# Attention rows that begin with three of four chunks projected, and a ranking product moved ahead of the first expert pass

## The chip, the cores and the metric

The kernel runs on one core of one Trainium2 chip. The metric is the device time of one execution in microseconds. Before the change three runs took 663.25, 667.98 and 668.09 us, a median of 667.98 us. The profiler recorded a separate execution of 672.11 us.

## The reference, cut to what matters

A macaron block: half a mixture-of-experts feed-forward, a causal attention, and again half a feed-forward, each with a residual add and a layer normalisation (without weights) ahead of it.

```python
x = x + 0.5 * ffn(layernorm(x))      # x: (4, 1024, 128) fp32
x = x + attn(layernorm(x))           # one head, d = 128, causal
x = x + 0.5 * ffn(layernorm(x))
# ffn: logits = x @ expert_sel.T (64 experts); the top 4 by sigmoid are the gates
#      out = sum over those 4 of (relu(x @ keys[e]) * gate) @ values[e]
# attn: Q, K, V = x @ W.T + b; softmax(causal(Q @ K.T / sqrt(128))) @ V
```

## The kernel before, in words

**Data.** The 4096 tokens are 32 tiles of 128 rows, in two halves of 16 tiles (HT). A half is four chunks of 4 tiles (CH), and two batch rows of the attention; a batch row is two chunks (BC), 8 tiles (BT). The residual stays on the chip in `res`, the normalised rows in `xln`.

**Order of the work.** Each feed-forward handles each half as one pass: routes 0 and 1 are the first feed-forward of the two halves, routes 2 and 3 the second. The program of TensorE (PE) shows the order: `route_blocks`, `route(1)`, `experts(0)`, `experts(1)`, `attend(0)`, `route(2)`, `attend(1)`, `route(3)`, `experts(2)`, `experts(3)`, and the final joins. `attend(0)` and `attend(1)` are called pair 0 and pair 1 below. VectorE (DVE) and ScalarE (ACT) have programs of the same order. Every engine works its own program in order, and semaphores join them. SP issues the plain loads and stores.

**Tokens to experts and back.** A route ranks the tokens of a half by expert, and its results are row numbers (`pos`). GpSimd (POOL) sends the normalised tokens to the sorted buffer in device memory, 64 indirect DMAs for a half (L555). It fetches the results with 64 more (L572, `gather`) into `yg`, a ring of 8 tiles. POOL does these strictly one after another: scatter 1, gather 0, gather 1, scatter 2, scatter 3, gather 2. DVE adds two gathered tiles to `res` at a time: `combine_pair`, 8 operations (L1675). In `experts(1)` it does so every fourth group, in line with the copying of expert keys to `wk` (L1700) that the next groups need.

**An expert pass** takes groups of 512 slots: PE transposes (L776), ACT copies (L1146), PE multiplies by the keys (L789), ACT takes relu (L1152), PE multiplies by the values (L800), ACT copies to `yout` (L1160), SP stores. In pass 0 four more matmuls of 512 columns stand in the third of the last 20 groups: `rank_first` (L755, L757), the ranks of the first half's tokens. They need `x_diag`, which DVE builds in the same stretch (L1528).

**Attention of a pair.** Each of the 4 chunks needs its statistics (DVE, `spread`, L1277 to L1289), the inverse deviation (ACT, `inverse_spread`, L1010 and L1012), the shift (DVE, L1293), the normalised rows (ACT, `normalise`, L1017), a transpose (PE, L611), a copy to `nT` (ACT, L1025), the products for Q, K and V (PE, `project`, L904 to L907), and their copies with bias (ACT, L1184 and L1187; DVE, L1768, `values_out`). Then 16 rows j = 0 to 15 follow, row j over j % 8 + 1 blocks of keys. For each: scores (PE, L931 and L934), maximum (DVE, `largest`, L1806), exponentials (ACT, L1219), transposes (PE, L944), copy (ACT, L1230), weighted values (PE, L954), and the add to `res` (DVE, L1850 and L1853). Scores are issued two rows ahead. `between(j)` is what DVE does for the other half inside pair 0: it combines tile pairs of gather 1, by a bound that grows with j.

**Places.** In pair 1 DVE also turns the second part of route 2's ranks into row numbers (`slots_of(0, slice(CH, HT))`), without which POOL can send only the first 16 of the 64 indirect DMAs of scatter 2. SP loads the input of `experts(2)` once scatter 2 has landed.

## Time and profile before

| What | Value |
|---|---|
| runs | 663.25, 667.98, 668.09 us, median 667.98 |
| profiled execution | 672.11 us, its span 670.4 us, mean granted TensorE clock 0.926 |
| busy | PE 570.3 us (85%), POOL 423.7 (63%), DVE 386.1 (58%), ACT 364.1 (54%) |
| chain that ended last | PE 56%, POOL 13%, DVE 10%, issue 9%, DMA 8%, ACT 4% |
| stretches | `experts(0)` from 100.8 us, `experts(1)` from 189.1, `attend(0)` from 268.7, its rows from 293.9 to 350.7, `attend(1)` from 371.5, its rows from 392.7 to 442.1, `experts(2)` from 457.2, `experts(3)` from 551.0, joins from 637.4 |

Times are microseconds from the start of the span. In a row of the trace's timeline stand the start, the length, engine, line, operation, what it writes and reads, the number of instructions merged in the row, and in brackets the idle time of the engine ahead of it with what ended it. A chain's share says what the end waited for; an engine's busy time off that chain can cost nothing.

### The profile page before, as it was taken

What the parts mean: (1) busy time and instruction counts of PE and PEld (TensorE: products, weight loads), DVE (VectorE), ACT (ScalarE), POOL (GpSimd) and SP (SyncE); (2) the same over time, 40 slices, a digit from 0 to 9 for tenths busy, and PEclk for the clock granted to TensorE, in tenths of its full rate; (3) what the DMA queues carried; (4) which work ended last, traced back from release to release, by engine and by line L of the source; (5) the groups of instructions that cost most, each with busy time, mean ns of one, the idle gap of its engine ahead of it and who ended that gap; (6) DMA issues with size and microseconds to landing.
All of it is one profiled execution on the core that took longest, in us unless ns stands there. A gap on an engine that the chain in (4) does not pass through costs nothing.

```text
span 670.4 us, 15657 instructions
## 1 busy us (share of the span) xinstructions
PE 570.3 (85%) x4257; PEld 510.9 (76%) x4258; DVE 386.1 (58%) x1843; ACT 364.1 (54%) x744; POOL 423.7 (63%) x462
## 2 busy tenths in 40 slices
PE   3699719999989998488895599978999999999697
PEld 2698609999979898356673367767998989999596
DVE  7776562238723554646578945677457453556662
ACT  5275305676757675554652555554755557766400
POOL 3065467777327777677763677774777736777662
PEclk9998957999999998697995799977989999999889
DMA  8999967898778885211211111115877657999794
GB/s 317 397 403 340 380 243 229 280 290 257 229 230 285 278 274 186 83 52 51 56 48 28 41 51 56 52 53 184 279 240 231 209 176 229 275 285 266 208 348 153
DMA packets 86714, 138.67 MB, mean 207 GB/s; under 512 B 12288, under 2 KB 48128, under 8 KB 83456
## 3 DMA queue, kind: packets, MB, share of 16 engines
q1 hardware_dynamic: 70320, 98.85, 44.2%
q0 software_dynamic: 15616, 38.04, 18.4%
q10 hardware_dynamic: 720, 1.08, 0.4%
q8 instruction: 28, 0.46, 0.3%
q14 instruction: 30, 0.25, 0.1%
HBM read 65.31 MB, written 72.61 MB: 206 GB/s over the span
## 4 chain that ended last, share of the span: by engine, by line
PE 56%; POOL 13%; DVE 10%; issue 9%; DMA 8%; ACT 4%; SPq 0%; DVEq 0%; ACTq 0%; POOLq 0%
PE bank L789 14%; PE bank L800 13%; POOL yg L572 12%; PE bank L776 7%; PE bank L877 4%; DMA sorted_in<-yg,work 4%; PE bank L931 3%; PE bank L954 3%; DVE res L1675 2%; PE bank L623 2%; PE bank L944 2%; PE bank L744 2%; DMA xin<-sorted_in 1%; DVE stats L1289 1%; PE bank L611 1%
## 5 line engine op out<-in xcount | busy, mean ns | idle before, releaser
L572 POOL DMA_INDIRECT yg<-sorted_out,pos x192 | 183.7, 957 | 95.4 <-issue 95.4
L555 POOL DMA_INDIRECT sorted_in<-xln,pos x192 | 187.1, 974 | 81.5 <-issue 57.3
L1700 DVE COPY wk<-keys_sb 128x128 f32 x528 | 89.8, 251 | 114.9 <-PE bank L789 102.3
L789 PE MATMUL bank<-sxT,wk 128*128 128x128 f32 x1056 | 144.6, 281 | 5.0 <-issue 3.9
L800 PE MATMUL bank<-vals_sb,hT 128*128 x1056 | 141.2, 278 | 0.0
L789 PEld LDWEIGHTS bank<-sxT,wk 128*128 128x128 f32 x1056 | 132.6, 197 | 7.4 <-issue 5.5
L800 PEld LDWEIGHTS bank<-vals_sb,hT 128*128 128x128 f32 x1056 | 130.0, 194 | 0.5
L1160 ACT COPY yout<-bank 128x512 f32<-128x512 f32 x132 | 77.4, 586 | 52.2 <-PE bank L800 33.1
L1146 ACT COPY sxT<-bank 128x512 f32<-128x512 f32 x132 | 77.9, 590 | 44.0 <-PE bank L776 41.7
L1152 ACT ACTIVATE hT<-bank 128x512 f32<-128x512 f32 x132 | 79.1, 599 | 37.5 <-PE bank L789 36.8
L776 PE MATMUL bank<-ident,xin 128*128 128x128 f32 x528 | 83.2, 282 | 16.4 <-DMA xin<-sorted_in 15.2
L1675 DVE SCALAR_TENSOR_TENSOR res<-yg,gate,res (+1 forms) x192 | 53.3, 348 | 48.8 <-DMA yg<-sorted_out,pos 48.8
L776 PEld LDWEIGHTS bank<-ident,xin 128*128 128x128 f32 x528 | 63.7, 145 | 21.3 <-issue 17.3
L541 POOL DMA_INDIRECT sorted_in<-yg,work x32 | 32.1, 1002 | 50.4 <-ACT yg L1137 44.2
L611 PE MATMUL bank<-ident,xln 128*128 128x128 f32 x96 | 19.4, 339 | 30.0 <-ACT xln L1017 14.4
L931 PE MATMUL bank<-work 128*128 128x512 f32 (+3 forms) x96 | 37.6, 504 | 3.4 <-DVE xin L1768 1.8
L611 PEld LDWEIGHTS bank<-ident,xln 128*128 128x128 f32 x96 | 13.6, 175 | 32.7 <-ACT xln L1017 17.2
L954 PE MATMUL bank<-xin,work 128*128 128x128 f32 x288 | 37.8, 278 | 0.0
L1230 ACT COPY work<-bank 128x128 f32<-128x128 f32 (+7 forms) x32 | 20.4, 636 | 31.9 <-PE bank L944 31.9
L954 PEld LDWEIGHTS bank<-xin,work 128*128 128x128 f32 x288 | 35.2, 195 | 0.0
L1017 ACT ACTIVATE xln<-res,shift,rstd 128x128 f32<-128x128 f32 x76 | 31.4, 486 | 4.8 <-DVE shift L1293 4.8
L1806 DVE TENSOR_REDUCE nmax<-bank 128x1 f32<-128x128 f32 (+7 forms) x32 | 24.1, 753 | 12.6 <-PE bank L934 12.6
(220 smaller groups left out, 757.4 us busy)
## 6 DMA issues: line engine op xcount, KB each, us to landing
xin<-sorted_in SPq DMA_DIRECT2D x132, 256.0 KB
sorted_out<-yout SPq DMA_DIRECT2D x128, 256.0 KB
sorted_in<-work SPq DMA_DIRECT2D x17, 1024.0 KB, 14.8
keys_sb<-in_L_ffn_keys_dram SPq DMA_DIRECT2D x4, 1024.0 KB, 42.4
vals_sb<-in_L_ffn_values_dram SPq DMA_DIRECT2D x4, 1024.0 KB, 42.6
sorted_in<-xln,pos POOLq DMA_INDIRECT x192, 2.2
yg<-sorted_out,pos POOLq DMA_INDIRECT x192
res<-in_L_attn_x_dram SPq DMA_DIRECT2D x8, 256.0 KB, 9.9
```

Of the source, the lines that this page charges most:

```text
L555: nc.gpsimd.indirect_dma_start(out=Xs[h], out_offset=bass.IndirectOffsetOnAxis(ap=pos[:, t, k:k + 1], axis=0), in_=xln[:, t, :], in_offset ...
L572: nc.gpsimd.indirect_dma_start(out=yg[:, m % YR, k, :], out_offset=None, in_=Ys[h], in_offset=bass.IndirectOffsetOnAxis(ap=pos[:, h * HT + ...
L776: last = nc.tensor.transpose(bank01[:, s, q * P:(q + 1) * P], xin[:, u, q, :], ident[:, :])
L789: last = nc.tensor.matmul(bank23[:, s, q * P:(q + 1) * P], wk[:, u, q, :], sxT[:, s, q * P:(q + 1) * P], start=True, stop=True)
L800: last = nc.tensor.matmul(bank45[:, s, q * D:(q + 1) * D], hT[:, s, q * P:(q + 1) * P], vals_sb[:, bass.ds(e, 1), :].rearrange("p o d -> p ...
L931: last = nc.tensor.matmul(score_bank[j % 2][:, c, 0:n], QT[:, row, i * P:(i + 1) * P], KT[:, row, c * 512:c * 512 + n], start=True, stop=n ...
L954: last = nc.tensor.matmul(bank23[:, j % 2, 0:D], PT[:, j % 2, n * P:(n + 1) * P], V[:, row, n, :], start=(n == 0), stop=(n == i))
L1146: nc.scalar.copy(sxT[:, u % 2, :], bank01[:, u % 2, :]).then_inc(sxT_ready, 1)
L1152: nc.scalar.activation(hT[:, (u + 1) % 2, :], bank23[:, (u + 1) % 2, :], ACT.Relu).then_inc(h_ready, 1)
L1160: nc.scalar.copy(yout[:, u % 2, :, :].rearrange("p q d -> p (q d)"), bank45[:, u % 2, :]).then_inc(y_ready, 1)
L1675: ins = nc.vector.scalar_tensor_tensor(tile_of(res, at), row, gate[:, bass.ds(at, 1), k:k + 1].rearrange("p o d -> p (o d)"), tile_of(res, ...
L1700: last = nc.vector.tensor_copy(wk[:, s, q, :], keys_sb[:, bass.ds(e, 1), :].rearrange("p o d -> p (o d)"))
```

## The change

Four things change.

1. `rank_first` moves on PE from inside `experts(0)` to ahead of it, and the two DVE operations that build `x_diag` move to the start of `route(1)` (`first_bases`).
2. In both pairs the rows of attention begin when three chunks are projected. The fourth chunk (`final`) is transposed at the end of row 1 and projected at the head of row 2 (`LAST_AT`), into banks that the early rows do not use, and the scores of row 4 wait for it.
3. DVE normalises all four chunks of pair 0 and the fourth of pair 1 (`normalise_chunk`), where ACT did. Chunks 0 to 2 of pair 0 get their statistics, and chunks 0 and 1 their normalised rows, within the last three groups of `experts(1)`.
4. In pair 0 the combines of gather 1 begin at row 3 and not ahead of the rows; in pair 1 `slots_of(0, slice(CH, HT))` stands behind the first two `largest` and not ahead of them.

```diff
@@ PE
-                    if r == 0 and g >= NGR[r] - UNROLLED[r]:
-                        rank_first(g - (NGR[r] - UNROLLED[r]))
...
-                for c in range(2 * BC + 1):
-                    if c < 2 * BC:
-                        turn_chunk(base + c, bank01[:, c % 2, :], pair * HT + c * CH)
-                    if c >= 1:
-                        project(c - 1)
+                turn(0)
+                for c in range(1, final):
+                    turn(c)
+                    project(c - 1)
+                project(final - 1)
...
-                    if j == 0:
-                        pe.wait_ge(q_ready, 2 * BC * (pair + 1))
-                        pe.wait_ge(k_ready, 2 * BC * (pair + 1))
-                        pe.wait_ge(v_ready, 2 * BC * (pair + 1))
+                    if j in (0, LAST_AT + 2):
+                        upto_c = 2 * BC * pair + (final if j == 0 else 2 * BC)
+                        pe.wait_ge(q_ready, upto_c)
+                        pe.wait_ge(k_ready, upto_c)
+                        pe.wait_ge(v_ready, upto_c)
...
                 for j in range(2 * BT):
+                    if j == LAST_AT:
+                        project(final)
...
                     weigh(j)
+                    if j == LAST_AT - 1:
+                        turn(final)
...
             route(1)
+            rank_first()
             experts(0)
@@ ACT
                     if r == 1 and g == NG - 2:
                         inverse_spread(ATT_BASE[0], 0)
-                        act.wait_ge(x_mm, 2 * HT)
-                        normalise(ATT_BASE[0], 0, 0)
+                        inverse_spread(ATT_BASE[0] + 1, 1)
+                    elif r == 1 and g == NG - 1:
+                        inverse_spread(ATT_BASE[0] + 2, 0)
...
                 probs_out(0)
+                spread_of(final)
                 for j in range(2 * BT):
+                    if j == LAST_AT:
+                        project_out(final)
...
+                    if j == LAST_AT - 1:
+                        turned_of(final)
@@ DVE
+            def normalise_chunk(pair, c):
+                shifts(ATT_BASE[pair] + c, c % 2)
+                dve.wait_ge(shift_ready, ATT_BASE[pair] + c + 1)
+                for q in range(CH):
+                    last = nc.vector.tensor_scalar(xln[:, pair * HT + c * CH + q, :], res[:, pair * HT + c * CH + q, :],
+                                                   rstd[:, c % 2, q:q + 1], shift[:, c % 2, q:q + 1], ALU.mult, ALU.add)
+                last.then_inc(normed, 1)
...
+                if r == 1:
+                    first_bases()
...
+                    if r == 1 and g == NG - 1:
+                        dve.wait_ge(x_mm, 2 * HT)
+                        normalise_chunk(0, 0)
+                        attend_spread(0, 2)
+                        normalise_chunk(0, 1)
                     step(g, N0[r] + g, g)
-                    if r == 1 and g == NG - 2:
+                    if r == 1 and g == NG - 3:
                         attend_spread(0, 0)
+                        attend_spread(0, 1)
...
+                    normalise_chunk(0, final - 1)
+                    for c in range(final - 1):
+                        values_out(c)
+                    dve.wait_ge(combined, HT - LAG)
+                    spread_rows(final % 2, final * CH, range(CH - LAG))
+                    for t in range(HT - LAG, HT, 2):
+                        combine_pair(t, t)
+                    values_out(final - 1)
+                    dve.wait_ge(combined, HT)
+                    spread(ATT_BASE[0] + final, final % 2, final * CH, first=CH - LAG)
...
                 largest(0)
                 largest(1)
+                normalise_chunk(pair, final)
+                if pair == 1:
+                    dve.wait_ge(ranks_out, HALVES + pair)
+                    slots_of(0, slice(CH, HT))
                 for j in range(2 * BT):
                     z = pair * 2 * BT + j
+                    if j == LAST_AT:
+                        values_out(final)
...
-            attend(0, lambda j: combine_next(min(4 + j // 3 * 2, YR)))
+            attend(0, lambda j: combine_next(min(j // 3 * 2, YR)))
```

Two places in the order of the instructions. The first is PE in a pair, around the early rows. Before, four projections (L904, L905, L907) stand ahead of the first scores (L931), and rows 1 to 4 run on without them:

```order
L934 MATMUL bank<-later,ident_b 128x128
L944 MATMUL bank<-ident,work 128x128 x3
L954 MATMUL bank<-xin,work 128x128 x2
L931 MATMUL bank<-work 128x512
L931 MATMUL bank<-work 128x128
```

With the change (lines counted in the new file, where the scores are L935):

```order
L938 MATMUL bank<-later,ident_b 128x128
L948 MATMUL bank<-ident,work 128x128 x3
L958 MATMUL bank<-xin,work 128x128 x2
L612 MATMUL bank<-ident,xln 128x128 x4
L904 MATMUL bank<-nT,wT 128x512
L905 MATMUL bank<-nT,wT 128x512
L907 MATMUL bank<-wT,nT 128x128 x4
L935 MATMUL bank<-work 128x512
L935 MATMUL bank<-work 128x128
```

The last chunk's transposes and projection have moved between the weighted values of row 1 and the scores of row 4.

The second is DVE in pair 1, from the last value copies to row 0. Before, the places (`pos`) stand first:

```order
L1341 SCALAR_TENSOR_TENSOR pos<-slot_tile,rank 128x48
L1768 TENSOR_TENSOR xin<-bank,bv_r 128x512 x3
L1806 TENSOR_REDUCE nmax<-bank 128x1 x3
L1850 RECIPROCAL rinv<-rowsum 128x1
L1853 SCALAR_TENSOR_TENSOR res<-bank,rinv,res 128x128
```

With the change (the maxima are L1816 here):

```order
L1331 TENSOR_SCALAR xln<-res,rstd,shift 128x128 x4
L1339 MAX slot<-prod 128x8 x12
L1341 TENSOR_SCALAR slot_i<-slot 128x48
L1342 TENSOR_SCALAR rank<-slot 128x48
L1344 TENSOR_SCALAR slot_tile<-slot_i 128x48
L1347 SCALAR_TENSOR_TENSOR pos<-slot_tile,rank 128x48
L1816 TENSOR_REDUCE nmax<-bank 128x1
L1866 RECIPROCAL rinv<-rowsum 128x1
```

The normalisation of the last chunk and the places have moved between the maxima of rows 0 and 1 and the maximum of row 2.

## Rows read from the trace of the kernel before

**Rows 1.** Timeline of PE in pass 0, around the four matmuls
```profile
147.76 1.06 PE L800 MATMUL bank<-vals_sb,hT 128*128 x8
...
151.39 0.66 PE L776 MATMUL bank<-ident,xin 128*128 128x128 f32 x4
```

**Rows 2.** Timeline, start of pass 0, start of gather 0
```profile
100.81 1.09 PE L776 MATMUL bank<-ident,xin 128*128 128x128 f32 x4 [11.57 <-DMA xin<-sorted_in]
...
195.23 0.99 POOL L572 DMA_INDIRECT yg<-sorted_out,pos  x1 [21.02 <-issue]
```

**Rows 3.** One line's instructions on DVE: durations min/median/max in ns
```profile
L1528 DVE TENSOR_TENSOR work<-ident,work x1: 1216/1216/1216, 137.7 to 137.7; 64x1024 f32<-64x1024 f32 x1
...
L1354 DVE TENSOR_SCALAR xln<-res,rstd,shift x4: 341/418/497, 353.0 to 444.5; 128x128 f32<-128x128 f32 x4
```

**Rows 4.** Timeline, end of pass 1 and start of pair 0
```profile
268.22 2.19 DVE L1675 SCALAR_TENSOR_TENSOR res<-yg,gate,res 128x128 f32<-128x128 f32 x8 [4.72 <-DMA yg<-sorted_out,pos]
...
268.50 0.21 ACT L1012 ACTIVATE rstd<-lnv 128x4 f32<-128x4 f32 x1
...
277.73 1.91 PE L904 MATMUL bank<-nT,wT 128*128 128x512 f32 x2
...
281.14 1.28 PE L907 MATMUL bank<-wT,nT 128*128 128x128 f32 x8
...
284.36 1.10 PE L904 MATMUL bank<-nT,wT 128*128 128x512 f32 x2
...
286.15 1.05 PE L907 MATMUL bank<-wT,nT 128*128 128x128 f32 x8
```

**Rows 5.** Timeline, rows 0 to 4 of pair 0
```profile
294.41 0.29 DVE L1806 TENSOR_REDUCE nmax<-bank 128x1 f32<-128x128 f32 x1 [0.70 <-PE bank L934]
...
300.81 2.19 DVE L1675 SCALAR_TENSOR_TENSOR res<-yg,gate,res 128x128 f32<-128x128 f32 x8 [3.44 <-DMA yg<-sorted_out,pos]
...
304.47 1.11 PE L944 MATMUL bank<-ident,work 128*128 128x128 f32 x4 [4.61 <-ACT work L1219]
...
310.57 1.67 PE L931 MATMUL bank<-work 128*128 128x512 f32 x4
```

**Rows 6.** Windows: stretch, length, busy (instructions), granted clock, DMA; PE's, then DVE's
```profile
304.40:309.10 4.70, 4.63 (x15) 0.52 0.21 56
...
261.68:263.51 1.83, 1.70 (x11) 1.00 0.52 160
```

**Rows 7.** Timeline of DVE after row 9 of pair 0
```profile
331.89 0.83 DVE L1806 TENSOR_REDUCE nmax<-bank 128x1 f32<-128x640 f32 x1 [1.55 <-PE bank L934]
```

**Rows 8.** Timeline, pair 1 ahead of its rows, and POOL's scatter 2
```profile
371.54 0.99 POOL L555 DMA_INDIRECT sorted_in<-xln,pos  x1 [11.73 <-DVE pos L1341]
...
382.80 2.09 DVE L1333 MAX8 slot<-prod 128x8 f32<-128x64 f32 x12
...
385.49 0.27 DVE L1341 SCALAR_TENSOR_TENSOR pos<-slot_tile,rank 128x48 uint32<-128x48 int32 x1
...
385.91 0.66 PE L611 MATMUL bank<-ident,xln 128*128 128x128 f32 x4 [3.27 <-ACT xln L1017]
```

**Rows 9.** The page's groups: count, busy us, mean ns, idle before
```profile
L555 POOL DMA_INDIRECT sorted_in<-xln,pos x192 | 187.1, 974 | 81.5 <-issue 57.3
```

**Rows 10.** Timeline, rows 0 to 6 of pair 1
```profile
393.21 0.29 DVE L1806 TENSOR_REDUCE nmax<-bank 128x1 f32<-128x128 f32 x1 [0.70 <-PE bank L934]
...
395.12 0.56 DVE L1806 TENSOR_REDUCE nmax<-bank 128x1 f32<-128x384 f32 x1 [0.94 <-PE bank L934]
...
397.35 1.25 PE L931 MATMUL bank<-work 128*128 128x512 f32 x4
...
402.40 1.67 PE L931 MATMUL bank<-work 128*128 128x512 f32 x4
```

**Rows 11.** Timeline, the start of `experts(2)`
```profile
453.55 8.86 SPq L446 DMA_DIRECT2D xin<-sorted_in  x7
...
457.18 1.97 PE L776 MATMUL bank<-ident,xin 128*128 128x128 f32 x8
```

More of the change, by code:

```diff
@@ L70, in moe_attention_macaron_kernel @@
     PLACED_BEFORE = [2, 0, 4, 6]
+    LAST_AT = 2
     ROUTE_BASE = [0, RC, 2 * RC + 2 * BC, 3 * RC + 4 * BC]
@@ L746, in rows_of, with rank_first @@
                 last.then_inc(x_mm, 1)
-            def rank_first(k):
-                if k == 2:
-                    pe.wait_ge(owner_ready, HALVES)
-                    pe.wait_ge(x_diag_ready, 1)
-                    th = HT // 2
-                    for j in range(2):
-                        ts = slice(j * th, (j + 1) * th)
-                        nc.tensor.matmul(bank67[:, j, :].rearrange("p (t e) -> p t e", e=E), before[:, :], mask_x[:, ts, 0, :],
-                                         start=True, stop=False)
-                        last = nc.tensor.matmul(bank67[:, j, :], ones_x[0:E, :], x_diag[:, ts, :].rearrange("p t e -> p (t e)"),
-                                                start=False, stop=True)
-                    last.then_inc(x_base_mm, 1)
+            def rank_first():
+                pe.wait_ge(owner_ready, HALVES)
+                pe.wait_ge(x_diag_ready, 1)
+                th = HT // 2
+                for j in range(2):
+                    ts = slice(j * th, (j + 1) * th)
+                    nc.tensor.matmul(bank67[:, j, :].rearrange("p (t e) -> p t e", e=E), before[:, :], mask_x[:, ts, 0, :],
+                                     start=True, stop=False)
+                    last = nc.tensor.matmul(bank67[:, j, :], ones_x[0:E, :], x_diag[:, ts, :].rearrange("p t e -> p (t e)"),
+                                            start=False, stop=True)
+                last.then_inc(x_base_mm, 1)
             owner_regs = [pe.alloc_register(f"pe_owner{q}") for q in range(SG)]
@@ L909, in project, with turn @@
                     last.then_inc(chunk_mm, 1)
-                for c in range(2 * BC + 1):
-                    if c < 2 * BC:
-                        turn_chunk(base + c, bank01[:, c % 2, :], pair * HT + c * CH)
-                    if c >= 1:
-                        project(c - 1)
+                def turn(c):
+                    turn_chunk(base + c, bank01[:, c % 2, :], pair * HT + c * CH)
+                turn(0)
[3 more added lines that the diff above has]
+                project(final - 1)
                 score_bank = (bank45, bank67)
@@ L1025, in copy_turned @@
                 nc.scalar.copy(nT[:, c, :], place).then_inc(nT_ready, 1)
-            def norm_steps(base, chunks, tile0, after=None, once=None, ahead=False):
-                def turned_out(c):
-                    copy_turned(base + c, c % 2, bank01[:, c % 2, :])
-                    if after is not None:
-                        after(c)
-                for c in range(chunks + 2):
-                    if c < chunks and (c > 0 or not ahead):
-                        inverse_spread(base + c, c % 2)
-                    if 0 <= c - 1 < chunks and (c > 1 or not ahead):
-                        normalise(base + c - 1, (c - 1) % 2, tile0 + (c - 1) * CH)
-                    if c == 1 and once is not None:
-                        once()
-                    if c >= 2:
-                        turned_out(c - 2)
             def route_part(r, c, part):
@@ L1181, in project_out @@
                     row, half = c // BC, c % BC
-                    to_q, to_k = place[c % 2]
+                    to_q, to_k = place[c % 2] if c < final else (bank45[:, 1, :], bank67[:, 1, :])
                     act.wait_ge(q_mm, n + 1)
@@ L1522, in position, with first_bases @@
                 nc.vector.tensor_tensor(x_pos[0:XH, t, :], x_pos_place(t), x_dump_p[0:XH, t, :], ALU.add).then_inc(x_pos_ready, 1)
-            def plan_first(k):
-                if k == 0:
-                    me.did(nc.vector.tensor_tensor(x_base, x_base, x_cnt, ALU.add))
-                    me.wait()
-                    nc.vector.tensor_tensor(x_diag, ident[0:E, 0:E].unsqueeze(1).to_broadcast([E, HT, E]),
-                                            x_base[0:E, :].unsqueeze(2).to_broadcast([E, HT, E]), ALU.mult).then_inc(x_diag_ready, 1)
-                elif k == 4:
+            def first_bases():
+                me.did(nc.vector.tensor_tensor(x_base, x_base, x_cnt, ALU.add))
+                me.wait()
+                nc.vector.tensor_tensor(x_diag, ident[0:E, 0:E].unsqueeze(1).to_broadcast([E, HT, E]),
+                                        x_base[0:E, :].unsqueeze(2).to_broadcast([E, HT, E]), ALU.mult).then_inc(x_diag_ready, 1)
+            def plan_first(k):
+                if k == 4:
                     dve.wait_ge(x_base_mm, 1)
@@ L1795, in attend @@
                     combine_next(4 * CH)
-                    attend_spread(pair, 3)
-                    shifts(ATT_BASE[pair] + 3, 1)
-                    dve.wait_ge(ranks_out, HALVES + pair)
-                    slots_of(0, slice(CH, HT))
-                    for c in range(1, 2 * BC):
+                    attend_spread(pair, final)
+                    for c in range(1, final):
                         values_out(c)
+                    dve.wait_ge(scattered[1], 16 * TOP * HT)
                 def largest(j):
```

40 lines of the change are left out of this document (16 added, 24 removed).

## The prediction

> **What bounds the kernel now.** I read the chain on the profile's page first: 56% PE, 13% POOL. The chain view in order of time then says which stretch is whose: pass 0 is PE's; from 195.2 us POOL's gathers carry the chain through pass 1 [rows 2]; from row 6 of pair 0 on it is PE, DVE and ACT in turn, up to `experts(2)`, and almost only PE after that. So a microsecond counts in full if it is taken from PE in pass 0, from the latency of a pair, or from the routes between.
>
> In pair 0 two things are to be seen. PE stands still between pass 1 and the first transposes, since ACT waits for a shift that DVE can only give after a combine, and that combine waited 4.72 us, until 268.22, for its gather [rows 4]. And after row 0 DVE waits 3.44 us for gathered tiles, PE 4.61 us behind it; PE then runs at a granted clock of 0.52, the 1.2 GHz level, for 4.7 us [rows 5, 6]. Pair 1 has neither: its rows are the clean measure [rows 10]. `experts(2)` has two gates that open almost together: route 3's products, and the input, loaded at 453.55 once scatter 2 has landed [rows 11].
>
> **The change, part by part.** Negative is faster.
>
> 1. *Ranking products.* They hold PE from the end of the values product (147.76 + 1.06) to 151.39 [rows 1]: **-2.6**. In their new place PE is idle for 11.57 us in any case, and waits for the input by DMA [rows 2]; four matmuls that took 2.6 us at the full clock fit even at half of it, and nothing but `experts(0)` queues behind them. `x_diag` costs DVE 1.2 us and its input 0.2 [rows 3] at the head of route 1. Behind it are the places of scatter 1, so POOL starts and ends that scatter 1.4 us later; but POOL then idled 21.02 us before gather 0 [rows 2]. Nothing. Gather 0 starts when pass 0 is stored, so it moves forward with PE.
>
> 2. *Start of pair 0.* I walk it in the old times. A chunk's statistics take DVE 1.83 [rows 6]; two now stand in free time before 266. ACT has chunk 0's deviation at 268.7 [rows 4]. A normalisation on DVE is one shift and four operations of 0.42 that overlap to 0.3 each: 1.4 [rows 3]. Chunk 0 is then normal at 270.1, chunk 2 has its statistics at 272.0, chunk 1 is normal at 273.4, the combine (2.19) ends at 275.6, chunk 2 is normal at 277.0. PE transposes chunk 1 until 274.6 and projects chunk 0. Before, that took 4.69 at the lower clock (277.73 to 282.42) and 2.84 at the full one (284.36 to 287.20) [rows 4]; I take 4.69 once, since gaps remain, and get 279.3, then 282.8 with the transpose and 285.6. DVE copies a value chunk (0.7), takes two tiles' statistics (0.5), combines (2.2), copies again (0.7) and ends the statistics (1.4): the first maximum comes at 288.4, not at 294.41 [rows 5]: **-6.0**, bounds -4.5 and -7.5 (first projection at the full clock). Gather 0's last tiles have landed by then. ACT's last `yout` copy no longer waits, so gather 1 starts some 1.4 sooner, which nobody needs.
>
> 3. *The gather that row 0 waited for.* From the first maximum to the scores of row 6 pair 0 takes 16.16 (294.41 to 310.57) and pair 1 takes 9.19 (393.21 to 402.40) [rows 5, 10]. The combine of tiles 2 and 3 moves to row 6, when they have long landed: **-7.0**.
>
> 4. *Chunk 3 inside pair 0's rows.* Let L be the first maximum. In the clean pair the maximum of row 2 is at L+1.9 and row 4's scores at L+4.1 [rows 10]. Now ACT's deviation comes after the first probabilities, at L+2.3, and DVE's normalisation ends at L+3.7, so row 2's maximum is at L+3.8. Its exponentials, transposes and copy end 2.5 later, ACT's exponentials of row 3 at L+7.2, its copy to `nT` at L+7.8. Only then can PE project (2.84), and the scores of row 4 wait for the value copy (0.7): L+11.5. **+7.4**, bounds +3.5 (PE's own work, if its waits lie in idle time) and +8.5.
>
> 5. *Combines at rows 9 and 12.* Two of 2.19 [rows 4] are new in that part. After row 9 DVE waited only 1.55 for PE [rows 7], and logits queue behind the combine: I take 1.8 and 0.9, **+2.7**, bounds 0 and 4.4.
>
> 6. *Start of pair 1.* PE waits 3.27 for chunk 3's rows before it may project chunk 2 [rows 8]. Now chunk 2 starts at 382.64 and ends at 385.5; with the value copy and the first scores the first maximum is at 386.8 and not at 393.21 [rows 10]: **-6.4**, bounds -5 and -7.
>
> 7. *Chunk 3 and the places in pair 1.* As in step 4, +7.4. But `slots_of` now also stands between the normalisation and row 2's maximum: 382.80 to 385.76 is 2.96 [rows 8]. **+10.3**, bounds +6.5 and +11.5. The places themselves come at 393.5 and not at 385.8. POOL's transfers take 0.97 and 0.30 between them (57.3 over 192) [rows 9], so its first 16 are sent by 391.8 (from 371.54 [rows 8]), and then stands some 2.4 us. Scatter 2 gates `experts(2)`'s input, but the products' path is later still, so this is covered.
>
> 8. *Clock.* In step 7 PE is idle from about 390 to 395. An idle of 4.61 put it at the 1.2 GHz level for 4.7 us [rows 5, 6], which costs half of that, 2.3. Part of it falls on waits: **+2.0**, bounds 0 and +4.6. The Trainium skill, in "TensorE: Matmul & The Clock Gate", Part 1, says that for modelling the warm-up penalty is under 1% of a typical span. Left out by that rule the sum would be 2.0 lower; the windows row speaks for keeping it.
>
> The passes 1, 2 and 3 and the end only shift. Sum: -2.6 - 6.0 - 7.0 + 7.4 + 2.7 - 6.4 + 10.3 + 2.0 = **+0.4**. On the profiled execution's 672.1 that is 672.5. That execution lies 4.1 above the median of 667.98, and a difference carries over: **668.4 us**. Pair 0 gains 2.9 by this, pair 1 loses 5.9, pass 0 gives 2.6.
>
> **The rivals.**
>
> *A. The rows absorb the fourth chunk (faster).* For it: PE was idle in pair 0 by waits, and step 4's chain of DVE, PE, ACT, PE is my walk, not a row. Then step 4 is +3.5, step 5 +1, and pair 1 is -6.4 + 6.5 = +0.1 with no clock loss. Now POOL's late places gate: +2.4 in place of +0.1. Sum: -2.6 - 6.0 - 7.0 + 3.5 + 1.0 + 2.4 = -8.7, so **659.3**. Against it: each engine works in order, and row 2's maximum stands behind the normalisation in both pairs. A rule of the Trainium skill bears here ("SBUF — State Buffer", section "SBUF: two separate sides"): a VectorE operation in a two-port mode locks GpSimd out of the port that its DMA descriptors go through. By it the four normalisations in pair 1 would add up to 1.7 to POOL's delay, 661.0 in this case. POOL's transfers ran beside much DVE work of that kind and took 0.97 in the mean [rows 9], so I add nothing.
>
> *B. The lower clock and the combines decide (slower).* Mechanism: PE waits in the early rows of both pairs, about 2 us before row 2's transposes and 1 us before the projection, and the clock falls in pair 0 too. Price: +2.3 there, +4.6 in place of 2.0 in pair 1, and the combines in full, 4.4 for 2.7: 0.4 + 2.3 + 2.6 + 1.7 = +7.0, so **675.0**. It decides once the level is still low when row 4's scores run. For it: one gap of 4.61 sufficed. Against it: gaps in pair 0 are half as long.
>
> *C. The ranking products' removal gives nothing,* if stores or loads limit pass 0 at that place: the page shows the DMA engines busy there. The sum is then +3.0, **671.0**. Against it: groups behind the four matmuls run at PE's pace. It lies in the main range.
>
> **The numbers.** The forecast, C included, has 0.58, with a range of its own of 663 to 673 from the bounds of steps 2, 4, 5 and 8. A has 0.27: my longest terms are walks, and errors in them would mostly be work that overlaps more than I allow. B has 0.15. 1% is 6.7 us, about what a measurement of this kernel can tell from no change (its three runs spread over 4.8). Faster by over 1%, below 661.3: most of A, 0.26. Slower, above 674.7: part of B and a little of the forecast's edge, 0.12. Within: 0.62. The range for 8 in 10 takes in A's centre and most of B: 658 to 675.
>
> **What would show it.** In the changed profile: no L755 or L757 group between the L800 groups of pass 0, and these groups' time 2.6 shorter (step 1); the first maximum of pair 0 some 19.7 us after pass 1's last product, where it was 25.7 (step 2); no wait of a combine for a DMA inside pair 0's rows (step 3); 11.5 us from first maximum to row 4's scores in pair 0 and 14.4 in pair 1 (steps 4, 7), with PE idle over 4 us before row 2's transposes in pair 1 and then a clock near 0.5 (step 8); a gap of 2.4 in scatter 2 after its 16th transfer (step 7). If the two stretches are near 8 us, A is right. If pass 1 itself changes length, which I hold fixed because POOL's gathers pace it, the sum is wrong in a place that I did not price.

## The result, and the profile after

The change makes the kernel slightly faster: 662.71 us median (659.24 to 666.26, 19 runs) against 666.98 us (661.28 to 669.83, 19 runs), a ratio of 0.9949 with an interval of 0.993 to 0.9967. That is 3.4 us by the ratio, where the forecast was a loss of 0.4 us. The time moved the other way than forecast, and by more than the measurement is uncertain. Every ratio here and below leaves out runs in a slower state of the chip, of which there was one, among the 12 of kernel 1.

The two profiled executions differ by more. That of before took 672.11 us, 5.1 above the median of those 19 runs; that of after took 663.98, 1.3 above its own. So of the 8.1 us between the two spans (670.4 and 662.3) less than half is the change's, and the excess must be looked for in stages that vary from run to run.

The page of after: PE's total is the same as before, and the chain that ended last shows POOL only 5% where it had 13%.

```profile
span 662.3 us, 15662 instructions
...
PE 570.8 (86%) x4257; PEld 507.5 (77%) x4258; DVE 392.3 (59%) x1863; ACT 358.0 (54%) x724; POOL 427.0 (64%) x462
...
PE 65%; DVE 11%; DMA 8%; issue 6%; POOL 5%; ACT 5%; SPq 0%; ACTq 0%; DVEq 0%; POOLq 0%
```

The start of pair 0, from the timeline of after (columns as in the rows of before: start, length, engine, line, operation, tiles, idle ahead of it). Gather 0's first fetch is at 190.24. Pass 1's last product ends at 262.15. The combine at 266.31 has no wait in front of it, where [rows 4] shows 4.72 us. The first maximum follows at 280.38, 18.2 us behind the last product; it was 25.7 [rows 5], since before pass 1 ended at 268.69:

```profile
266.59 2.10 PE L800 MATMUL bank<-vals_sb,hT 128*128 x16
```

And after:

```profile
190.24 0.99 POOL L573 DMA_INDIRECT yg<-sorted_out,pos  x1 [14.47 <-issue]
...
260.05 2.10 PE L800 MATMUL bank<-vals_sb,hT 128*128 x16
...
262.46 1.11 DVE L1331 TENSOR_SCALAR xln<-res,rstd,shift 128x128 f32<-128x128 f32 x4
...
266.31 2.18 DVE L1684 SCALAR_TENSOR_TENSOR res<-yg,gate,res 128x128 f32<-128x128 f32 x8
...
267.36 1.92 PE L904 MATMUL bank<-nT,wT 128*128 128x512 f32 x2
...
276.95 1.05 PE L907 MATMUL bank<-wT,nT 128*128 128x128 f32 x8
...
280.38 0.62 DVE L1816 TENSOR_REDUCE nmax<-bank 128x1 f32<-128x128 f32 x2
```

Chunk 3 inside pair 0's rows, same timeline. The normalisation stands ahead of row 2's maximum, as step 4 walked it; the copy to `nT` comes at L+6.1 (L is the first maximum), the projection at L+6.7, row 4's scores at L+10.6. The last thing that they waited for was DVE's value copy.

```profile
282.51 1.12 DVE L1331 TENSOR_SCALAR xln<-res,rstd,shift 128x128 f32<-128x128 f32 x4
...
283.54 0.55 DVE L1816 TENSOR_REDUCE nmax<-bank 128x1 f32<-128x384 f32 x1
...
286.49 0.59 ACT L1034 COPY nT<-bank 128x512 f32<-128x512 f32 x1
...
287.12 1.12 PE L904 MATMUL bank<-nT,wT 128*128 128x512 f32 x2 [0.84 <-ACT nT L1034]
...
290.99 1.32 PE L935 MATMUL bank<-work 128*128 128x512 f32 x4 [0.99 <-DVE xin L1784]
```

The same stretch in pair 1. The places (MAX8 and what follows) stand between the normalisation and row 2's maximum; POOL stood 2.39 us until they were there. PE stood 4.09 us until row 2's maximum had come and ACT had made its exponentials. Row 4's scores come at L+16.3, where they came at L+4.1 [rows 10].

```profile
376.01 0.29 DVE L1816 TENSOR_REDUCE nmax<-bank 128x1 f32<-128x128 f32 x1 [0.77 <-PE bank L938]
...
379.88 1.57 DVE L1339 MAX8 slot<-prod 128x8 f32<-128x64 f32 x9
...
382.14 0.55 DVE L1816 TENSOR_REDUCE nmax<-bank 128x1 f32<-128x384 f32 x1
...
382.50 0.96 POOL L556 DMA_INDIRECT sorted_in<-xln,pos  x1 [2.39 <-DVE pos L1347]
...
383.45 0.55 PE L948 MATMUL bank<-ident,work 128*128 128x128 f32 x3 [4.09 <-ACT work L1212]
...
385.81 2.07 PE L904 MATMUL bank<-nT,wT 128*128 128x512 f32 x2 [0.68 <-ACT nT L1034]
...
392.28 1.32 PE L935 MATMUL bank<-work 128*128 128x512 f32 x4 [0.99 <-DVE xin L1784]
```

Windows of after: the first projection of pair 0, chunk 3's projection in pair 1, and the rows behind it. The columns are the stretch, its length, the busy time of PE, PEld, DVE, ACT and POOL, the granted clock, the DMA share and GB/s. The first two ran at the 1.2 GHz level, after PE had stood idle for 2.14 us and for 4.09 us.

```profile
266.40:272.10 5.70, 5.65 (x16) 3.59 (x17) 3.28 (x13) 1.96 (x3) 4.49 (x4) 0.52 0.17 46
...
385.81:391.30 5.49, 5.48 (x12) 3.11 (x12) 0.00 (x0) 1.37 (x2) 4.00 (x5) 0.50 0.14 48
392.28:412.00 19.72, 19.23 (x134) 15.51 (x135) 9.68 (x33) 10.68 (x24) 14.84 (x17) 1.00 0.16 54
```

The lengths of the stages, read between such rows in every kernel that ran (us; L is a pair's first maximum, "row 15" is the end of the last addition to `res` of a pair, "experts(2)" its first transposes; kernels 1 to 10 are those of the experiments). Gather 0 starts within the passes, so the first two columns overlap:

| kernel | passes 0, 1 | gather 0's start to L | L to row 15 | to pair 1's L | L to row 15, pair 1 | to experts(2) |
|---|---|---|---|---|---|---|
| before | 167.9 | 99.2 | 56.2 | 42.6 | 48.9 | 15.1 |
| the change | 162.8 | 90.1 | 57.7 | 37.9 | 61.0 | 14.1 |
| 1 products only | 161.5 | 98.9 | 56.1 | 42.6 | 48.9 | 15.2 |
| 2 bound only | 164.3 | 98.6 | 53.1 | 42.4 | 49.1 | 15.2 |
| 3 pair 1 as before | 162.4 | 90.1 | 57.9 | 43.2 | 48.8 | 15.1 |
| 4 places ahead of the rows | 161.6 | 90.2 | 57.8 | 37.7 | 55.6 | 14.7 |
| 5 products and bound | 161.7 | 98.9 | 51.4 | 42.6 | 50.5 | 14.4 |
| 6 four chunks ahead | 164.0 | 99.9 | 51.2 | 42.6 | 48.9 | 17.5 |
| 7 old bound | 162.2 | 91.1 | 68.3 | 42.5 | 49.1 | 15.2 |
| 8 split waits | 162.1 | 89.2 | 56.8 | 38.0 | 53.5 | 15.4 |
| 9 transposes early | 161.2 | 90.1 | 55.0 | 37.9 | 54.6 | 14.4 |
| 10 both | 161.3 | 90.5 | 54.8 | 37.8 | 54.2 | 14.7 |

The passes' column shows where most of the excess lies: the profile of before is 3.6 us longer there than that of kernel 2, which has the same passes.

### The profile page after: what moved, and what is told of

It reads as the page before. It is cut to its first block, busy times and chain, and to the rows that moved or that the text cites. A ratio compares the mean times of both kernels' runs of the same rounds, so it can differ in the third digit from the quotient of the medians.

```text
span 662.3 us, 15662 instructions
## 1 busy us (share of the span) xinstructions
PE 570.8 (86%) x4257; PEld 507.5 (77%) x4258; DVE 392.3 (59%) x1863; ACT 358.0 (54%) x724; POOL 427.0 (64%) x462
## 4 chain that ended last, share of the span: by engine, by line
PE 65%; DVE 11%; DMA 8%; issue 6%; POOL 5%; ACT 5%; SPq 0%; ACTq 0%; DVEq 0%; POOLq 0%
PE bank L789 18%; PE bank L800 16%; PE bank L776 8%; POOL yg L573 4%; PE bank L875 4%; DMA sorted_in<-yg,work 4%; PE bank L935 2%; DVE res L1684 2%; PE bank L958 2%; PE bank L745 2%; DMA xin<-sorted_in 2%; PE bank L624 2%; PE bank L948 1%; DMA sorted_out<-yout 1%; PE bank L904 1%
## 5 line engine op out<-in xcount | busy, mean ns | idle before, releaser
L573 POOL DMA_INDIRECT yg<-sorted_out,pos x192 | 186.1, 969 | 87.1 <-issue 85.9
L1709 DVE COPY wk<-keys_sb 128x128 f32 x528 | 91.2, 253 | 115.1 <-PE bank L789 95.7
L789 PEld LDWEIGHTS bank<-sxT,wk 128*128 128x128 f32 x1056 | 131.2, 195 | 7.9 <-ACT sxT L1136 5.9
L1150 ACT COPY yout<-bank 128x512 f32<-128x512 f32 x132 | 77.4, 586 | 51.2 <-PE bank L800 36.3
L935 PE MATMUL bank<-work 128*128 128x512 f32 (+3 forms) x96 | 36.8, 494 | 7.2 <-DVE xin L1784 4.2
L948 PE MATMUL bank<-ident,work 128*128 128x128 f32 x144 | 21.7, 278 | 12.1 <-ACT work L1212 12.1
L745 PE MATMUL bank<-xln,work 128*112 128x128 f32 x192 | 29.8, 308 | 2.4 <-ACT yg L1127 2.4
## 6 DMA issues: line engine op xcount, KB each, us to landing
sorted_in<-work SPq DMA_DIRECT2D x17, 1024.0 KB, 14.4
```

The lines of the kernel that those rows point to most:

```text
L573: nc.gpsimd.indirect_dma_start(out=yg[:, m % YR, k, :], out_offset=None, in_=Ys[h], in_offset=bass.IndirectOffsetOnAxis(ap=pos[:, h * HT + ...
L789: last = nc.tensor.matmul(bank23[:, s, q * P:(q + 1) * P], wk[:, u, q, :], sxT[:, s, q * P:(q + 1) * P], start=True, stop=True)
L935: last = nc.tensor.matmul(score_bank[j % 2][:, c, 0:n], QT[:, row, i * P:(i + 1) * P], KT[:, row, c * 512:c * 512 + n], start=True, stop=n ...
L1150: nc.scalar.copy(yout[:, u % 2, :, :].rearrange("p q d -> p (q d)"), bank45[:, u % 2, :]).then_inc(y_ready, 1)
L1709: last = nc.vector.tensor_copy(wk[:, s, q, :], keys_sb[:, bass.ds(e, 1), :].rearrange("p o d -> p (o d)"))
```

## The experiments

In their expectations P stands for the prediction's own prices. M is a reading made after the result was known: the early start gives 8 us and chunk 3 in the rows costs 5. Ratios are to the kernel before, run beside it on the same chip; differences in us are ratios times 667, the median of before.

**1. The ranking products alone.** Before, with `rank_first()` ahead of `experts(0)` and `first_bases` at the head of `route(1)`, as in the diff of the change.

> The kernel before with the first part of the change alone: the four ranking matmuls ahead of the first expert pass, x_diag built in route 1. Theory P (the sizes of the prediction): 2.6 us faster than before, ratio 0.996, and PE goes without the gap between the values products. Theory Q (the passes gave more than priced, since from the first transposes to the end of pass 1 the profile of the change is 5.1 us shorter, 162.8 for 167.9): 5 us faster, ratio 0.9925. Theory R (loads and stores pace pass 0 anyway): no difference.

Measured: 665.6 us, 12 runs, 0.9967 (0.9933 to 1.0001), so -2.2. Step 1 stands, though the interval touches 1 and rival C is not excluded by this run alone. The table supports the step: the passes take 161.2 to 164.0 us in the ten kernels with the products moved, and 164.3 and 167.9 in the two without.

**2. The combines' bound alone.**

```diff
-            attend(0, lambda j: combine_next(min(4 + j // 3 * 2, YR)))
+            attend(0, lambda j: combine_next(min(j // 3 * 2, YR)))
```

> The kernel before with only the bound of the combines in pair 0 changed, so that tiles of gather 1 are combined after rows 3, 6, 9 and 12 and none ahead of row 3. Theory P: minus 7.0 for the gather that row 0 waited for, plus 2.7 for combines after rows 9 and 12, so 4.3 us faster, ratio 0.9935, no wait of a combine for a DMA inside the rows. Rival: the wait moves to a later combine or to POOL through its ring of 8 tiles, and nothing is gained.

Measured: 661.99 us, 12 runs, 0.9937 (0.9909 to 0.9966), so -4.2. Steps 3 and 5 gave -4.3 together. In the trace no combine inside pair 0's rows waits for a DMA, in this kernel or in the change.

**3. Pair 1 as before.** The change, with `final` equal to 4 in pair 1 and the old order of its DVE part.

```diff
-                final = 2 * BC - 1
+                final = 2 * BC - 1 if pair == 0 else 2 * BC
...
-                    if j == LAST_AT:
+                    if pair == 0 and j == LAST_AT:
```

> The change without its part in pair 1: there all four chunks are projected ahead of the rows, ScalarE normalises, and the places stand where they stood. Theory P: pair 1's part costs 5.9 us, so this is about 5.9 faster than the change; beside before it is 9 to 10 us faster, ratio 0.985 to 0.987. Rival: what pair 1 loses is hidden behind scatter 2 or given back in route 3, and this equals the change, ratio 0.995.

Measured: 656.92 us, 5 runs, 0.9861 (0.982 to 0.9901). The whole change ran at 0.9949, so pair 1's part costs 5.9 us of 667, with some 2.9 either way by the two intervals. That is the forecast's sum for steps 6 to 8, so the error is not to be found there. The change would be better without this part.

**4. The places ahead of the rows in pair 1.**

```diff
+                    dve.wait_ge(ranks_out, HALVES + pair)
+                    slots_of(0, slice(CH, HT))
                     for c in range(1, final):
                         values_out(c)
...
                 normalise_chunk(pair, final)
-                if pair == 1:
-                    dve.wait_ge(ranks_out, HALVES + pair)
-                    slots_of(0, slice(CH, HT))
```

> The change with the places of pair 1 (slots_of for tiles 4 to 15) moved ahead of the value copies of chunks 1 and 2, where VectorE waited 2.3 and 1.9 us for PE. Theory P: the 3.0 us ahead of row 2's maximum go, the 4.1 us idle of PE before row 2's transposes shrinks to about 1.2, and the clock stays at the 2.4 GHz level: 5 us faster than the change, ratio to before about 0.987; from first maximum to row 4's scores in pair 1 about 10.6 us as in pair 0, for 16.3. Rival: only the 3.0 go, the clock falls anyway: ratio 0.990. Rival: PE's time there is hidden: no gain over the change.

Measured: 657.22 us, 6 runs, 0.9883 (0.9843 to 0.9922), 4.4 us better than the change. The interval holds both 0.987 and the first rival's 0.990; the trace decides. In the table pair 1's rows are 5.4 us shorter. About half of that is DVE's 2.8 us for the places. The rest is the slow clock: PE now stands only 1.33 us there, its granted clock from 376 to 386 is 1.00, and the projection gets the 2.6 us back.

**5. Products and bound together.** The edits of 1 and 2. With 1 to 3 measured, what is left of pair 0 is the early start and chunk 3 in the rows (steps 2 and 4); this kernel is their base.

> The kernel before with two parts of the change: the ranking products moved and the combines' bound lowered; both pairs otherwise as before. Of the two theories on pair 0, both put this kernel near 0.990 of before (-2.2 or -2.6 for the products, -4.3 for the bound). It is the base for what is left of pair 0, the early start and chunk 3 inside the rows together. Theory P (the prediction's prices, -6.0 and +7.4): the kernel with the whole of the change but pair 1's part, which ran at 0.986, should then be 1.4 us SLOWER than this one, so this one would be at 0.984. Theory M (early start -8, chunk 3 in the rows +5, as the stretches of the profiles read): that kernel is about 3 us faster than this one, so this one is at 0.990. Rival N: the two parts do not add, since a combine that no longer waits in the rows waits ahead of them: then 0.993 or more.

Measured: 660.49 us, 6 runs, 0.9912 (0.988 to 0.9944). Kernel 3 is 0.9861, so steps 2 and 4 together give -3.4 us. P said +1.4, M -3. The two intervals together leave some 3.5 us either way, so the ratios favour M without proving it, and the traces have to say where the difference is. Rival N's 0.993 is inside the interval too, but the rows are 4.6 us shorter than in kernel 1 and nothing ahead of them is longer, as the next rows show. First fetch of gather 0, combine ahead of the rows, first maximum, in kernel 5:

```profile
190.61 0.99 POOL L572 DMA_INDIRECT yg<-sorted_out,pos  x1 [14.99 <-issue]
...
263.91 2.19 DVE L1676 SCALAR_TENSOR_TENSOR res<-yg,gate,res 128x128 f32<-128x128 f32 x8 [5.40 <-DMA yg<-sorted_out,pos]
...
289.49 0.29 DVE L1807 TENSOR_REDUCE nmax<-bank 128x1 f32<-128x128 f32 x1 [0.70 <-PE bank L931]
```

And in kernel 1:

```profile
188.66 0.99 POOL L572 DMA_INDIRECT yg<-sorted_out,pos  x1 [13.66 <-issue]
...
261.88 2.19 DVE L1676 SCALAR_TENSOR_TENSOR res<-yg,gate,res 128x128 f32<-128x128 f32 x8 [3.59 <-DMA yg<-sorted_out,pos]
...
287.52 0.29 DVE L1807 TENSOR_REDUCE nmax<-bank 128x1 f32<-128x128 f32 x1 [0.70 <-PE bank L931]
```

From gather 0's first fetch to the first maximum it is 98.9 us in both, though pass 1's last product ends 1.2 sooner by that measure in kernel 5, and the combine waits 1.8 longer. In all four kernels with the old start (before, 1, 2, 5) that distance is 98.6 to 99.2, while the distance from pass 1's last product runs from 25.7 to 27.3. So in these four profiles the old start hung on POOL's gather. With the new start of three chunks the distance is 89.2 to 91.1.

**6. All four chunks ahead of the rows in pair 0.** Kernel 3 with the early start kept. In the DVE part, with `last = 3`:

```diff
                     dve.wait_ge(combined, HT)
                     spread(ATT_BASE[0] + last, last % 2, last * CH, first=CH - LAG)
+                    normalise_chunk(0, last)
+                    values_out(last)
...
-                if pair == 0:
-                    normalise_chunk(pair, final)
```

> The changed kernel with pair 1 as before, and in pair 0 all four chunks projected ahead of the rows, the fourth normalised by DVE behind its statistics; the early start of the first three chunks stays. By the engines' order the fourth chunk then puts the first maximum about 7 us later (statistics, deviation, normalisation, transposes, copy, projection, value copy in a row: 280.4 to 287.6), and the rows are clean. Theory P (chunk 3 inside the rows costs 7.4): the same time as with chunk 3 in the rows, 0.986. Theory M (inside the rows it costs 4.7 to 5): 2.3 us slower than that, 0.9895. In the profile: first maximum 24 to 25 us behind pass 1's last product, and 53 (M) or 51.5 (P) from there to the last row's addition.

Measured: 660.05 us, 6 runs, 0.9896 (0.9859 to 0.9933), M's number for the time, but the interval overlaps kernel 3's. The trace does not bear out either theory as a whole. The first maximum is 26.9 us behind pass 1's last product, where both had 24 to 25, and the rows take 51.2, P's number (51.5) and not M's (53). Against kernel 3 the first maximum comes 9.8 us later by gather 0's start and the rows are 6.7 shorter (51.2 against 57.9), so up to row 15 in front costs 3.1 us more than inside. A second difference lies further on: `experts(2)` begins 17.5 us behind row 15, and 15.1 in kernel 3. The last transfer of scatter 2 took 3.00 us there (last section). So the time alone does not say what the place of chunk 3 is worth. PE stood 4.42 us for the last normalisation, and its granted clock was 0.50 from 280.30 to 282.00 and 0.71 from there to the first maximum. This takes back part of what clean rows give:

```profile
280.30 1.12 PE L612 MATMUL bank<-ident,xln 128*128 128x128 f32 x4 [4.42 <-DVE xln L1337]
...
282.09 2.07 PE L904 MATMUL bank<-nT,wT 128*128 128x512 f32 x2 [0.68 <-ACT nT L1038]
...
288.08 0.29 DVE L1827 TENSOR_REDUCE nmax<-bank 128x1 f32<-128x128 f32 x1 [0.70 <-PE bank L942]
```

**7. The old bound with the new start.** Kernel 3 with `min(4 + j // 3 * 2, YR)`.

> The changed kernel with pair 1 as before, and with the old bound of the combines between pair 0's rows. Additive theory P: the gain of the bound (-7.0 + 2.7 = -4.3) is lost, 0.9925. Theory K, that start and bound are coupled: the gathered tiles land by pass 1's end and not by the rows' start (32 us behind the last product, so near 294), so the earlier the rows begin, the longer the combine behind row 0 waits; row 3's maximum goes from 4 us to about 16 behind the first one, the copy of chunk 3 stands behind it on ACT, and with 2.7 to 4 for the later combines given back it is 8 to 9.5 us slower than without: 0.999. In the profile: a combine behind row 0 with an idle of 8 us or more on a DMA in front of it.

Measured: 667.45 us, 12 runs, 1.0018 (0.9985 to 1.0051). Theory K, and somewhat more than it said: the bound is worth 4.2 us in the kernel before and 10.5 in the new one. Timeline of kernel 7, its first maximum at 279.00:

```profile
291.56 2.19 DVE L1685 SCALAR_TENSOR_TENSOR res<-yg,gate,res 128x128 f32<-128x128 f32 x8 [6.30 <-DMA yg<-sorted_out,pos]
...
293.67 0.68 DVE L1819 TENSOR_REDUCE nmax<-bank 128x1 f32<-128x512 f32 x1
...
295.69 2.08 PE L904 MATMUL bank<-nT,wT 128*128 128x512 f32 x2 [10.79 <-ACT nT L1034]
```

The combine still starts 31.5 us behind pass 1's last product (32.1 in [rows 5]). Gather 1 sets it, wherever the rows begin. DVE waited 6.30 and PE 10.79; DVE's idle was some 2 us less than the 8 or more expected, since the first combine behind row 0 had nothing to wait for and filled that time.

**8. Split waits, later normalisation.** Kernel 4, with the normalisation behind row 2's maximum and each copy of chunk 3 waited for where its bank or tile is used.

```diff
-                    if j in (0, LAST_AT + 2):
-                        upto_c = 2 * BC * pair + (final if j == 0 else 2 * BC)
+                    if j == 0:
+                        upto_c = 2 * BC * pair + final
                         pe.wait_ge(q_ready, upto_c)
                         pe.wait_ge(k_ready, upto_c)
                         pe.wait_ge(v_ready, upto_c)
+                    elif j == LAST_AT + 2:
+                        pe.wait_ge(q_ready, 2 * BC * (pair + 1))
+                    elif j == LAST_AT + 3:
+                        pe.wait_ge(k_ready, 2 * BC * (pair + 1))
...
                 def turn_probs(j):
+                    if j == LAST_AT + 2:
+                        pe.wait_ge(v_ready, 2 * BC * (pair + 1))
```

> The changed kernel with three edits: in pair 1 the places of the scatter stand ahead of the rows again, in both pairs chunk 3's normalisation on DVE stands behind row 2's maximum and not ahead of it, and chunk 3's three copies are waited for where each one's bank or tile is used (queries at row 4's scores, keys at row 5's, values at row 4's transposes), not all three at row 4's scores. The first edit alone ran at 0.988. If row 4's scores are held by DVE and ACT as my walk of steps 4 and 7 says, the second edit takes 1 us from row 2's maximum in each pair and the third 1 us from row 4's scores: -2 to -4 in all, 0.983 to 0.985. Rival: what is held there is PE's own order behind the projection, at the lower clock, and DVE's normalisation only becomes late for the transposes: 0.988, no gain.

Measured: 653.92 us, 6 runs, 0.9832 (0.9788 to 0.9875), within the first theory's 0.983 to 0.985. Row 4's scores come at L+9.7 in pair 0 (10.6 in the change) and L+8.8 in pair 1 (16.3).

**9. Chunk 3's transposes early.** Kernel 8 with the normalisation ahead of row 2's maximum again, and `turn(final)` ahead of `turn_probs(2)` on PE, `turned_of(final)` ahead of `probs_out(2)` on ACT.

> As the kernel with chunk 3's copies waited for one by one and the places ahead of the rows, but with the normalisation again ahead of row 2's maximum, and now PE transposes chunk 3 ahead of row 2's probabilities (it was behind row 1's weighted sum) and ACT copies it ahead of row 2's copy and row 3's exponentials. In the trace of the change PE is idle there from 283.6 to 284.85, and chunk 3's rows are normal at 283.63. If the chain DVE, PE, ACT, PE of step 4 is what holds row 4, the projection starts about 1.4 us sooner in each pair than 6.7 us behind the first maximum, and with the split waits row 4's scores come at 8.2 to 8.5 us behind it: 0.982 to 0.984. If ACT's order is what holds it, since row 2's copy and row 3's exponentials now come later, nothing is gained over 0.985.

Measured: 656.09 us, 6 runs, 0.9853 (0.9815 to 0.9892). The ratio is just outside the theory's 0.982 to 0.984, the interval holds both that and no gain, and the runs spread over 8.8 us, so the time does not decide. The trace shows the mechanism: row 4's scores at L+7.9 in pair 0, and the stretch to row 15 there is 1.8 shorter than kernel 8's.

**10. Both.** Kernel 8 with the new order of the transposes.

```diff
+                    if j == LAST_AT - 1:
+                        turn(final)
                     if j + 1 < 2 * BT:
                         turn_probs(j + 1)
...
                     weigh(j)
-                    if j == LAST_AT - 1:
-                        turn(final)
```

ACT's copy to `nT` moves ahead in the same way, as in kernel 9.

> The kernel that ran at 0.983 (split waits, normalisation behind row 2's maximum, places ahead of the rows), with chunk 3's transposes ahead of row 2's probabilities on PE and its copy ahead of row 2's on ACT. There its projection starts 6.08 us behind the first maximum in pair 1. By the same walk it now starts at 5.1, since rows normal at L+3.7 are transposed until L+4.4 and copied until L+5.0: 1 us less in each pair, 0.980. If row 2's transposes, which then wait for chunk 3's rows, delay row 2 and 3 by as much as the projection gains: 0.983.

Measured: 653.91 us, 6 runs, 0.979 (0.9761 to 0.982), the lowest ratio of all: some 14 us under before and 10.6 under the change. A gain over kernel 8 is not shown: the medians are equal (653.91 and 653.92), the intervals overlap, and while pair 0's rows are 2.0 us shorter, pair 1's are 0.7 longer (54.2 against 53.5). The timeline of kernel 10 has chunk 3's projection in pair 1 at L+5.1, as walked, and no idle in front of it:

```profile
372.25 0.29 DVE L1824 TENSOR_REDUCE nmax<-bank 128x1 f32<-128x128 f32 x1 [0.77 <-PE bank L942]
...
377.32 1.12 PE L904 MATMUL bank<-nT,wT 128*128 128x512 f32 x2
```

## Why the prediction was wrong, by its own steps

The parts measured apart follow one another in ratios: products -2.2, bound -3.7 on top of them (kernels 1 to 5), steps 2 and 4 -3.4 (5 to 3), pair 1 +5.9 (3 to the change). Against the forecast's -2.6, -4.3, +1.4 and +5.9 one term stands out: **the early start of pair 0 with chunk 3 in its rows, 4.8 us from what steps 2 and 4 said.** The traces give 3.7 of it: 2.8 in step 2 and 0.9 in step 4. The mechanisms of these two steps were right; their sizes were not, and both erred towards too slow.

1. *Ranking products, -2.6.* -2.2 by the runs. Right. Rival C is not borne out, though the interval does not exclude it.
2. *Start of pair 0, -6.0.* **This step failed in size, and in what it was measured from.** The trace gives -7.5 from pass 1's last product, the edge of its own bounds, and -8.8 from gather 0's start (98.9 to 90.1, the mean of the old start's four kernels against kernel 3's and the change's). One part is my walk: I added combine, transposes and projection end to end. In the trace the combine begins while the normalisation still runs (266.31, the normalisation of chunk 1 from 265.28), a second projection follows every 2.6 us and not every 2.84, and the last statistics run beside the first scores. The other part is the zero point. I read 25.7 off one profile as a fixed latency behind PE; kernels 1, 2 and 5 show that it is what remains of a gather's time once pass 1 has ended, 1.0 us less in that profile than the mean of those three.
3. *The gather that row 0 waited for, -7.0,* and 5. *combines at rows 9 and 12, +2.7.* -4.3 together; by the runs -4.2 alone, -3.7 on top of the products; the rows are 4.6 shorter in kernel 5 than in kernel 1. Right as a sum. But the prediction added it to step 2 as if each stood alone. Kernel 7 shows that they do not: without the new bound the start still moves forward by about 8 us (98.9 to 91.1), and the rows are 10.4 longer than with it. The total was not wrong by this, since the change makes both edits.
4. *Chunk 3 inside pair 0's rows, +7.4.* **Mis-sized.** ACT's copy to `nT` came at L+6.1 and not at L+7.8; from there to row 4's scores it took 4.5 and not 3.7, so these came at L+10.6 and not at L+11.5. At row 15 the insertion had cost 6.5 (kernel 5 to kernel 3). Again operations overlapped where I had set them end to end: row 2's maximum starts at L+3.2 and not L+3.8, and its copy ends at L+5.5 and not L+6.3.
6. *Start of pair 1, -6.4.* -4.7 in the trace, from row 15 (42.6 to 37.9). **Also mis-sized**, too much gain by 1.7 and outside its bounds by 0.3. Most of that is a clock that the step did not price. In the change chunk 1's projection takes 4.3 us to chunk 2's (367.44 to 371.75), with a granted clock of 0.66 from 366.90 to 371.90; before, the same projection took 2.8 (379.86 to 382.63) at 1.00. Chunk 1's projection in the change, and before:

```profile
367.44 1.92 PE L904 MATMUL bank<-nT,wT 128*128 128x512 f32 x2
...
371.75 1.02 PE L904 MATMUL bank<-nT,wT 128*128 128x512 f32 x2
```

```profile
379.86 1.02 PE L904 MATMUL bank<-nT,wT 128*128 128x512 f32 x2
...
381.58 1.05 PE L907 MATMUL bank<-wT,nT 128*128 128x128 f32 x8
```

7. and 8. *Chunk 3, places and clock, +10.3 and +2.0.* +12.1 for pair 1's rows, against 12.3. Row 4's scores were at L+16.3, against 14.4 and 2.0 for the clock. Right. POOL stood 2.39 against 2.4, which is partly luck: the step's own times, 391.8 and 393.5, leave about 2. The projection took 5.49 us at the 1.2 GHz level; in kernel 10, at the 2.4 GHz level, it takes 2.9 (377.32 to 380.19).

Of TensorE's clock "TensorE: Matmul & The Clock Gate", Part 1, in the Trainium skill, says that the penalty is under 1% of a typical span. The trace agrees in size: the difference of 2.6 us is 0.4% of the span. It is nevertheless of the order of the whole result.

The sum of steps 6 to 8 is +7.4 in the trace, where +5.9 was forecast. That the ratios gave +5.9 is partly luck, since two stretches that the forecast held fixed became shorter. The stretch from pair 1's row 15 to `experts(2)` is 1.0 shorter than before, and that from there to the end 2.0; the forecast had both fixed. The last stretch is also shorter in kernels 4, 8, 9 and 10 than in 1 to 3, 5, 6 and 7, 207.5 to 209.7 against 209.8 to 212.3 us. Why pair 1's order should matter there was not settled, and with one profile of each kernel it may be variation from run to run.

Of the rivals, A had the sign, and its doubt of the walks was right. Its mechanism, rows that absorb the fourth chunk, was not: pair 0's chunk cost 6.5 and not 3.5, and the rows of pair 1 did not absorb theirs. B's lower clock in pair 0 came only at the first projection, where step 2 had it.

## What to carry to other kernels

Before you take a distance in the trace as a latency, ask which engine's event it keeps constant: here the old start of the rows stood 99 us behind the first fetch of POOL's gather in four kernels, but 25.7 to 27.3 us behind PE's last product. Ask too which edits depend on each other: the later combines gave 4.2 us alone and 10.5 with the early start, and the early start with chunk 3 in the rows gave nothing without them (kernel 7 against kernel 1). A walk that adds up durations end to end came out too long in steps 2 and 4, and it does not see a clock that is still low, as in step 6; each hand-over that is seen elsewhere in the same trace should take its start-to-start distance from there. And of a change in several parts the sum can hide one that loses: leaving pair 1 as it was took 5.9 us off, and moving one block of DVE work from behind the first maxima to ahead of them took 4.4.

## What the runs showed of the hardware

Some of POOL's indirect DMA instructions took far longer than the usual 0.94 to 0.97 us. Each of those below was running while a long operation of DVE ended, and itself ended 0.8 us later. Beside a scan over bf16 one took 3.03 us in kernel 3 (and one 2.64 in the change):

```profile
348.79 2.27 DVE L1382 TENSOR_TENSOR_SCAN runs<-restart,mask 128x1024 bf16<-128x1024 bf16 x1
348.79 3.03 POOL L573 DMA_INDIRECT yg<-sorted_out,pos  x1 [0.30 <-issue]
```

In the change two others ran beside a combine. Behind the first combine DVE normalises, as in six of the other kernels with the new start; behind the second it takes statistics. So what the two share is the combine, not what follows it. A third fetch, at 277.10, also began during a combine and took only 1.01 us, so not every overlap counts:

```profile
266.31 2.18 DVE L1684 SCALAR_TENSOR_TENSOR res<-yg,gate,res 128x128 f32<-128x128 f32 x8
...
267.25 2.05 POOL L573 DMA_INDIRECT yg<-sorted_out,pos  x1 [0.30 <-issue]
...
365.73 2.17 DVE L1684 SCALAR_TENSOR_TENSOR res<-yg,gate,res 128x128 f32<-128x128 f32 x8
366.76 1.98 POOL L556 DMA_INDIRECT sorted_in<-xln,pos  x1 [0.30 <-issue]
```

The first two normalisations of pair 0, and pair 1's at 378.33, lengthened nothing by more than 0.07 us. "SBUF — State Buffer", section "SBUF: two separate sides", in the Trainium skill, has VectorE's two-port modes lock GpSimd out of its descriptors' port. For the fp32 normalisations in pair 1, where rival A weighed it at up to 1.7 us, the measured addition is nothing (0.95 and 0.96 us beside them). The scan and the combines look like such a hold, of 2.1 us in kernel 3 and 1.1 and 1.0 in the change, but no run took the operations apart, so the cause is not shown.

In the change none of these transfers stands in the chain that ended last. In kernel 6 one probably held back what followed. The last transfer of scatter 2 ran beside the scan, the load of the input began 1.3 us behind it, and `experts(2)` 2.9 us behind the load, as in kernel 3:

```profile
441.06 2.27 DVE L1387 TENSOR_TENSOR_SCAN runs<-restart,mask 128x1024 bf16<-128x1024 bf16 x1
441.11 3.00 POOL L556 DMA_INDIRECT sorted_in<-xln,pos  x1 [0.30 <-issue]
...
448.26 1.94 PE L776 MATMUL bank<-ident,xin 128*128 128x128 f32 x8 [2.67 <-issue]
```
